# Unread TensorE products ahead of each normalisation's turns, and another place for the key turn in the fourth attention

## The chip, the cores and the metric

The program runs on 1 core of one Trainium2 chip. Its time is the device time of one execution in microseconds (us). Three executions of the kernel before took 1708.52, 1711.38 and 1714.29 us, median 1711.38 us.

## The reference, cut to what matters

The input x is 1024 tokens of 256 numbers (16 sequences of 64), with as many context tokens. Four layers follow, each an attention onto the context and a feed-forward part, and each part begins with a normalisation of every token:

```
x = x + tanh(g_xattn[i]) * attention_i(_layernorm(x), ctx)
x = x + tanh(g_ffn[i])   * ffn_i(_layernorm(x))            # i = 0..3

def _layernorm(x, axis=-1, eps=1e-05):
    return (x - mean(x)) / sqrt(var(x) + eps)
```

So there are eight normalisations. The four feed-forward parts are mixtures of experts (with a router) or gated products. The fourth attention has 16 query heads of 128 in two kinds, one half of it onto the tokens themselves and one onto the context. It rounds its inputs and its output to 8-bit floats, and normalises each head's queries and keys before the softmax:

```
q = _ln(q, qln_w, qln_b); k = _ln(k, kln_w, kln_b)     # over the 128 of a head
core = softmax(q k / sqrt(128)) v                      # and the same with qx, kx, vx of the context
out = einsum(_div_clamp_fp8(cat(core, xout), proj_smooth), wproj) * scales
```

## The kernel before

The program is written by hand, engine by engine. Each part of the network is a block in which every engine has its own instruction list; engines wait for one another by semaphores, and no engine begins a block before all have ended the one before. Nothing reorders the lists: the order of the code is the order of the queue.

**A normalisation** (`layernorm`, line 202) is one block, run eight times. VectorE (DVE) takes the statistics of the 8 token tiles in two halves (L221, L224, L227). GpSimd (POOL) takes the power -1/2 (L245; in the fourth attention, `twice=True`, a longer chain, L248 to L253). ScalarE (ACT) normalises the first four tiles (L265), VectorE the last four (L230). TensorE (PE) turns each tile by two transposes, 16 in all, into banks 0 to 3 of PSUM (`pe_transpose_tokens`, L176), and waits ahead of each tile for its normalised rows. ACT copies the four banks to `xT` (L184). Up to the first normalised tile PE has nothing to do in this block. The next block's first product is named by its line: L447 where a router follows, L1703, L2624, L2841 or L2242 in the attentions.

**The fourth attention** (`attn3`, line 2109) goes in 32 steps of one token tile and four heads each (`i`, plus four steps to drain): units 2, 0, 3, 1 of 8 tiles, of which units 2 and 3 attend to the context. The work is a pipeline over the steps. In step i PE does, in this order:

- `project(i, 0..3)`: queries (two), keys, values of tile i (L2242; for context keys and values L2237), into two banks of PSUM in turn
- `output(i-4)`: the output product of tile i-4, 16 matmuls (L2293)
- `turn(i-1, 0)`: four transposes of the normalised keys (L2251), which wait for POOL's normalisation
- `turn_probs(i-2)`: four transposes of the softmax (L2269)
- `turn(i-1, 1)`, `turn(i-1, 2)`: eight transposes of the queries (L2251); the second group uses the bank that held the keys and waits until ACT has stored them
- `values(i-2)` (L2280), which wait for ACT's copy of the turned softmax, and `scores(i-1)` (L2260), which wait for all three stores of keys and queries

ACT's list in a step ends with: copy of the values out of PSUM (L2325), sometimes scaling and splitting of weights (L2368, L2380), store of the keys `kT` (L2334), copy of the softmax `probsT` (L2344), two stores of the queries `qT` (L2334), scaling of the attention's output (L2352). VectorE begins a step with the maximum over the scores of two steps back (L2508) and takes in the output product by L2530. POOL normalises the heads (L2435, L2439).

Of the kernel before, what the change touches and what calls it, by code (L numbers as in the profile page):

```python
# [169 lines left out]
def pe_transpose_tokens(c, pe, src, ready, transposed):  # L170

    for t in range(NT):
        if ready is not None:
            pe.wait_ge(ready[t * len(ready) // NT], t % (NT // len(ready)) + 1)
        for k in range(KC):
            last = c.nc.tensor.transpose(c.psum[:, t // 2, k * 256 + t % 2 * P:k * 256 + t % 2 * P + P],  # L176
                                         src[:, t, k * P:(k + 1) * P], c.ident[:])
        last.then_inc(transposed, 1)


def act_store_transposed(c, act, dst, transposed, stored):
    for g in range(NT // 2):
        act.wait_ge(transposed, 2 * g + 2)
        c.nc.scalar.activation(dst[:, :, g * 256:(g + 1) * 256],  # L184
                               c.psum[:, g, :].rearrange("p (k n) -> p k n", k=KC), ACT.Copy).then_inc(stored, 1)
# [16 lines left out]
def layernorm(c, src, dst, dstT, eps=1e-5, clear=None, transfers=None, zeros=None, twice=False):  # L202
# [3 lines left out]
    with ExitStack() as st:  # L206
# [4 lines left out]
        with nc.Block() as block:  # L211
# [3 lines left out]
            @block.vector  # L215
            def _(dve):

                chain, v = Chain(dve, chain_s), nc.vector
                for half in halves:
                    for t in half:  # L220
                        chain.add(v.bn_stats(c.stats[:, t, :], src[:, t, :]))  # L221
                    chain.join()
                    for t in half:
                        chain.add(v.bn_aggr(c.mv[:, t, :], c.stats[:, t, :]))  # L224
                    chain.join()
                    part = slice(half[0], half[-1] + 1)
                    v.tensor_scalar(c.ve[:, part], c.mv[:, part, 1], eps, None, ALU.add).then_inc(var_ready, 1)  # L227
                dve.wait_ge(rstd_ready, 2)
                for t in halves[1]:
                    last = v.tensor_scalar(dst[:, t, :], src[:, t, :], c.mv[:, t, 0:1], c.rstd[:, t:t + 1],  # L230
                                           ALU.subtract, ALU.mult)
                    last.then_inc(late_ready, 1)
# [37 lines left out]
            if dstT is not None:  # L270
                @block.tensor
                def _(pe):
                    pe_transpose_tokens(c, pe, dst, (norm_ready, late_ready), transposed)


# [1356 lines left out]
def wait(eng, sem, value):  # L1632

    if not isinstance(value, int) or value > 0:
        eng.wait_ge(sem, value)
# [473 lines left out]
def attn3(c, before):  # L2109
# [3 lines left out]
    with ExitStack() as st:  # L2113
# [53 lines left out]
        def live(n):  # L2167
            return 0 <= n < NS
# [10 lines left out]
        def slot(n, j):  # L2179

            return 3 * (n % 2) + j
# [13 lines left out]
        with nc.Block() as block:  # L2195
# [10 lines left out]
            def _(pe):  # L2206
# [39 lines left out]
                def turn(n, j):  # L2246
                    m = 3 * n + j
                    pe.wait_ge(norm_ready, m + 1)
                    wait(pe, stored, m - 1)
                    for h in range(4):  # L2250
                        last = nc.tensor.transpose(ps[:, 2 + m % 2, h * P:(h + 1) * P],  # L2251
                                                   qs[:, slot(n, j), h * HD:(h + 1) * HD], c.ident[:])
                    last.then_inc(turned, 1)
# [31 lines left out]
                def output(n):  # L2285
                    x = n // 8
                    bank = free_ring(("F", n, 0))
                    pe.wait_ge(a_ready, n + 1)
                    if n % 8 == 0:
                        pe.wait_ge(lo_done, number[x, "p1"] + 1)  # L2290
                    for h in range(8):
                        for low in range(2):
                            last = nc.tensor.matmul(ps[:, bank, 0:HID], attnT[:, h, :], weights.wp[:, x % 2, low, h, :],  # L2293
                                                    start=h == 0 and low == 0, stop=h == 7 and low == 1)
                    last.then_inc(f_ready, 1)

                for i in range(NS + 4):
                    if live(i):
                        for j in range(4):
                            project(i, j)  # L2300
                    if live(i - 4):
                        output(i - 4)
                    if live(i - 1):
                        turn(i - 1, 0)
                    if live(i - 2):
                        turn_probs(i - 2)
                    if live(i - 1):
                        turn(i - 1, 1)
                        turn(i - 1, 2)
                    if live(i - 2):  # L2310
                        values(i - 2)
                    if live(i - 1):
                        scores(i - 1)
# [880 lines left out]
```

## Time and profile before

| what | value |
|---|---|
| runs | 1708.52, 1711.38, 1714.29 us |
| profiled execution, its own time | 1710.84 us |
| its span | 1709.1 us |
| mean granted TensorE clock | 0.866 |
| PE busy | 1429.0 us (84%) |
| DVE busy | 1043.5 us (61%) |
| ACT busy | 709.8 us (42%) |
| POOL busy | 528.9 us (31%) |
| fourth attention, with its normalisation | 1101.0 to about 1543 us of the span |

The span is what the trace covers; the execution's own time is 1.74 us longer. The page's PEclk line gives the clock that TensorE was granted in each fortieth of the span, in tenths of full speed; 1.00 is 2.4 GHz and 0.50 is 1.2 GHz. A busy share says little of a program in which the stages have different limits: for each stage one reads which engine waits for which.

### The profile page before, as it was taken

How to read it: one execution, taken by the hardware profiler on the slowest of the kernel's cores; microseconds unless marked ns; L12 is line 12 of the kernel's file. 1: busy time of each engine (PE TensorE's matmuls, PEld its weight loads, DVE VectorE, ACT ScalarE, POOL GpSimd, SP SyncE). 2: the span in 40 equal slices, each digit the busy share in tenths (PEclk: the TensorE clock that was granted, in tenths of full speed). 3: DMA queues.
4: the chain of work that ended last, by engine and by line, in shares of the span. 5: the costliest groups of instructions: out<-in, count | busy, mean ns of one | idle time of the engine just before them, and what ended most of it. 6: DMA issues, size and time to landing. Idle time of an engine off the chain costs nothing. (4 is left out here: it accounts for less than half of the span.)

```text
span 1709.1 us, 23831 instructions
## 1 busy us (share of the span) xinstructions
PE 1429.0 (84%) x7960; PEld 986.6 (58%) x7960; DVE 1043.5 (61%) x2533; ACT 709.8 (42%) x1390; POOL 528.9 (31%) x755
## 2 busy tenths in 40 slices
PE   5999996799999788766777469568899999985997
PEld 3666565455555474442333357345677778874796
DVE  4676763522222484548888442778999899883322
ACT  3454541211111131058888211157667676651110
POOL 2121210100000101011111133567878898852111
PEclk8899996799999899965555579769999999996999
DMA  5000001223223002029999745211200010003792
GB/s 210 1 0 0 0 0 39 68 86 86 86 86 92 15 1 59 19 53 180 186 187 183 205 143 168 67 37 38 63 26 26 26 38 1 2 1 142 264 320 77
DMA packets 182092, 140.31 MB, mean 82 GB/s; under 512 B 143116, under 2 KB 161388, under 8 KB 179692
## 3 DMA queue, kind: packets, MB, share of 16 engines
q1 hardware_dynamic: 175980, 105.13, 25.1%
q0 software_dynamic: 5728, 33.95, 5.7%
q8 instruction: 53, 0.87, 0.2%
q14 instruction: 43, 0.35, 0.1%
q10 hardware_dynamic: 288, 0.00, 0.0%
HBM read 94.09 MB, written 9.31 MB: 61 GB/s over the span
## 5 line engine op out<-in xcount | busy, mean ns | idle before, releaser
L2439 POOL TENSOR_SCALAR qs<-qs,neg_mean,rstdh 128x128 f32<-128x128 f32 x384 | 217.3, 583 | 3.3
L896 PE MATMUL psum<-xT,wgu 128*128 128x512 f32 x384 | 175.1, 600 | 2.2 <-PEq L842 2.2
L3033 DVE TENSOR_REDUCE m<-psum 128x1 f32<-128x1024 f32 x128 | 151.8, 1220 | 33.5 <-PE psum L2957 31.6
L3003 ACT ACTIVATE pi<-psum,nb,sq 128x1024 uint16<-128x1024 f32 x128 | 153.2, 1201 | 20.0 <-POOL nb L3021 18.8
L929 DVE TENSOR_TENSOR hT<-psum,silu 128x512 f32<-128x512 f32 x48 | 33.2, 692 | 183.6 <-ACT silu L919 183.6
L245 POOL TENSOR_TENSOR rstd<-ve,mhalf 128x4 f32<-128x4 f32 x14 | 14.4, 1027 | 392.2 <-DVE ve L227 392.2
L919 ACT ACTIVATE silu<-psum 128x512 f32<-128x512 f32 x48 | 28.7, 597 | 217.8 <-PE psum L896 217.8
L896 PEld LDWEIGHTS psum<-xT,wgu 128*128 128x128 f32 x384 | 73.8, 193 | 76.1 <-issue 73.7
L2957 PE MATMUL psum<-kT,qT 64*128 64x512 bf16 x256 | 76.9, 600 | 28.2 <-ACT pi L3003 24.8
L1959 POOL TENSOR_TENSOR rstdh<-veh,mhalf 128x4 f32<-128x4 f32 x40 | 40.3, 1008 | 185.1 <-DVE veh L1868 185.1
L176 PE MATMUL psum<-ident,norm 128*128 128x128 f32 x144 | 34.6, 431 | 75.2 <-ACT norm L265 65.9
L2435 POOL TENSOR_TENSOR rstdh<-veh,mhalf 128x12 f32<-128x12 f32 x32 | 73.7, 2303 | 62.6 <-DVE veh L2502 62.6
L907 PE MATMUL psum<-wd,hT 128*128 128x256 f32 x384 | 90.8, 379 | 0.4 <-DVE hT L934 0.4
L907 PEld LDWEIGHTS psum<-wd,hT 128*128 128x128 f32 x384 | 72.9, 190 | 30.8 <-issue 22.3
L3021 POOL TENSOR_SCALAR nb<-m,less 128x1 f32<-128x1 f32 x128 | 34.2, 267 | 178.1 <-DVE m L3033 178.1
L2488 DVE BATCH_NORM_STATS2 st<-qs 128x6 f32<-128x128 f32 x384 | 80.1, 275 | 13.8 <-ACT qs L2325 13.8
L2967 PEld LDWEIGHTS psum<-v,pT 128*128 128x128 bf16 x1024 | 37.2, 105 | 86.9 <-DMA pT<-pi 69.6
L2242 PE MATMUL psum<-wq,xq 128*128 128x512 f32 x256 | 71.4, 422 | 9.6 <-DVE xq L2464 9.3
L2293 PE MATMUL psum<-wp,attnT 128*128 128x256 f32 x512 | 74.1, 299 | 3.6 <-DVE attnT L2464 3.6
L2293 PEld LDWEIGHTS psum<-wp,attnT 128*128 128x128 f32 x512 | 67.4, 197 | 12.0 <-issue 10.2
L176 PEld LDWEIGHTS psum<-ident,norm 128*128 128x128 f32 x144 | 25.9, 217 | 83.7 <-ACT norm L265 74.0
L2325 ACT ACTIVATE qs<-psum 128x512 f32<-128x512 f32 x96 | 56.8, 601 | 41.6 <-PE psum L2242 26.7
(394 smaller groups left out, 3219.0 us busy)
## 6 DMA issues: line engine op xcount, KB each, us to landing
experts<-in_L_w SPq DMA_DIRECT2D x16, 608.0 KB, 6.5
wgu<-in_L_gu SPq DMA_DIRECT2D x30, 256.0 KB, 2.6
by_row<-L_comb SPq DMA_DIRECT2D x16, 384.0 KB, 4.3
by_row<-L_comb SPq DMA_DIRECT2D x16, 256.0 KB, 4.3
raw<-in_L_wproj SPq DMA_DIRECT2D x8, 512.0 KB, 3.6
L_outs<-xg SPq DMA_DIRECT2D x31, 128.0 KB, 3.3
wd<-in_L_dn SPq DMA_DIRECT2D x24, 128.0 KB, 2.5
L_wq<-in_L_wq SPq DMA_DIRECT2D x1, 2048.0 KB, 12.7
```

Source lines behind the costliest of these rows:

```text
L176: last = c.nc.tensor.transpose(c.psum[:, t // 2, k * 256 + t % 2 * P:k * 256 + t % 2 * P + P], src[:, t, k * P:(k + 1) * P], c.ident[:])
L896: last = nc.tensor.matmul(c.psum[:, 2 * half + side, :], wgu[:, u, k, side * P:(side + 1) * P], c.xT[:, k, half * HALF:(half + 1) * HALF], ...
L907: last = nc.tensor.matmul(c.psum[:, 4 + 2 * half + q // 2, q % 2 * HID:(q % 2 + 1) * HID], hT[:, half, q * P:(q + 1) * P], wd[:, u, :], st ...
L2242: last = nc.tensor.matmul(ps[:, bank, :], xq[:, XQ[s], k, tile], w_[:, low, k, :], start=k == 0 and low == 0, stop=k == KC - 1 and low == 1)
L2293: last = nc.tensor.matmul(ps[:, bank, 0:HID], attnT[:, h, :], weights.wp[:, x % 2, low, h, :], start=h == 0 and low == 0, stop=h == 7 and ...
L2325: nc.scalar.activation(dst, ps[:, place["P", n, j] % 2, :], ACT.Copy).then_inc(evacuated, 1)
L2435: chain.after(g.tensor_tensor(rstd[:, n % 2, :], ve[:, n % 2, :], mhalf[:], ALU.pow))
L2439: last = g.tensor_scalar(part, part, neg_mean[:, n % 2, col:col + 1], rstd[:, n % 2, col:col + 1], ALU.add, ALU.mult)
L2488: chain.add(g.bn_stats(st6[:, 4 * ((1, 2, 0)[j]) + h, :], qs[:, slot(n, (1, 2, 0)[j]), h * HD:(h + 1) * HD]))
L2957: last = nc.tensor.matmul(c.psum[:, 2 * ((i * H + h) % 3) + f, :], qT[rows, int(h % 2 != f), h // 2, i * P:(i + 1) * P], kT[rows, h, :], s ...
L3003: nc.scalar.activation(pi[:, h % RING2, :], c.psum[:, 2 * ((i * H + h) % 3):2 * ((i * H + h) % 3) + 2, :].rearrange("p b n -> p (b n)"), A ...
L3033: g.tensor_reduce(m[:, h:h + 1], c.psum[:, 2 * ((i * H + h) % 3):2 * ((i * H + h) % 3) + 2, :], XY, ALU.max).then_inc(max_ready, 1)
```

## The change

Two edits. First, `layernorm` gets a call of a new function ahead of the turns on PE: three products of the identity with 512 columns of `ctxT` (five in the fourth attention, where `twice` is true), each written to bank 7 of PSUM, which nobody reads. They wait for nothing. Second, in the fourth attention's step `turn(i-1, 0)` now stands ahead of `output(i-4)`.

```diff
@@ -176,6 +176,12 @@
+def keep_busy(c, pe, n):
+
+    for _ in range(n):
+        c.nc.tensor.matmul(c.psum[:, 7, :], c.ident[:], c.ctxT[:, 0, 0:512], start=True, stop=True)
 
@@ -270,6 +276,7 @@
             if dstT is not None:
                 @block.tensor
                 def _(pe):
+                    keep_busy(c, pe, 5 if twice else 3)
                     pe_transpose_tokens(c, pe, dst, (norm_ready, late_ready), transposed)
 
@@ -2298,10 +2305,10 @@
                     if live(i):
                         for j in range(4):
                             project(i, j)
+                    if live(i - 1):
+                        turn(i - 1, 0)
                     if live(i - 4):
                         output(i - 4)
-                    if live(i - 1):
-                        turn(i - 1, 0)
                     if live(i - 2):
                         turn_probs(i - 2)
```

The lines behind the first edit move down by 7 in the changed kernel.

The first place: PE's list at the normalisation ahead of the fourth attention (L176 is its 16 turns; `ident` is the identity, `kv` the weights for context keys and values), before:

```order
L1238 UNCONDITIONAL_BRANCH
L271 UNCONDITIONAL_BRANCH
L176 MATMUL psum<-ident,norm 128x128 x16
L211 UNCONDITIONAL_BRANCH
L2205 UNCONDITIONAL_BRANCH
L2242 MATMUL psum<-wq_426,xq 128x512 x8
L2237 MATMUL psum<-kv_305,ctxT 128x512 x4
L2242 MATMUL psum<-wq_426,xq 128x512 x8
L2237 MATMUL psum<-kv_305,ctxT 128x512 x4
```

and in the changed kernel:

```order
L277 UNCONDITIONAL_BRANCH
L184 MATMUL psum<-ctxT,ident 128x512 x5
L176 MATMUL psum<-ident,norm 128x128 x16
L217 UNCONDITIONAL_BRANCH
L2212 UNCONDITIONAL_BRANCH
L2249 MATMUL psum<-wq_426,xq 128x512 x8
L2244 MATMUL psum<-kv_305,ctxT 128x512 x4
L2249 MATMUL psum<-wq_426,xq 128x512 x8
L2244 MATMUL psum<-kv_305,ctxT 128x512 x4
L2258 MATMUL psum<-ident,qs 128x128 x12
```

Five products (L184) stand ahead of the turns, behind the block's start; nothing else moved. At the other seven normalisations three stand there.

The second place: PE's list over one step of the fourth attention in its last unit of eight tiles (`wq`, `wk`, `wv` project, `wp` is the output product's weight, `ident,qs` are turns of keys or queries, `ident,probs` the turns of the softmax), before:

```order
L2242 MATMUL psum<-wq_426,xq 128x512 x8
L2242 MATMUL psum<-wk_427,xq 128x512 x4
L2242 MATMUL psum<-wv_428,xq 128x512 x4
L2293 MATMUL psum<-wp_429,attnT 128x256 x16
L2251 MATMUL psum<-ident,qs 128x128 x4
L2269 MATMUL psum<-ident,probs 128x128 x4
L2251 MATMUL psum<-ident,qs 128x128 x8
L2280 MATMUL psum<-probsT,v 128x128 x8
L2260 MATMUL psum<-kT,qT 128x64 x8
L2242 MATMUL psum<-wq_426,xq 128x512 x8
```

and in the changed kernel:

```order
L2249 MATMUL psum<-wq_426,xq 128x512 x8
L2249 MATMUL psum<-wk_427,xq 128x512 x4
L2249 MATMUL psum<-wv_428,xq 128x512 x4
L2258 MATMUL psum<-ident,qs 128x128 x4
L2300 MATMUL psum<-wp_429,attnT 128x256 x16
L2276 MATMUL psum<-ident,probs 128x128 x4
L2258 MATMUL psum<-ident,qs 128x128 x8
L2287 MATMUL psum<-probsT,v 128x128 x8
L2267 MATMUL psum<-kT,qT 128x64 x8
L2249 MATMUL psum<-wq_426,xq 128x512 x8
```

The four key turns (x4) now stand ahead of the output product; the turns of the softmax stand right behind it. The step's other rows stand as before. It is so in each of the 28 steps that have both an output product and a key turn ahead of the drain, and in the first step of the drain.

## Rows read from the trace of the kernel before

**Rows 1.** The page: span; the clock granted to TensorE, in 40 slices.

```profile
span 1709.1 us, 23831 instructions
...
PEclk8899996799999899965555579769999999996999
```

**Rows 2.** Timeline, second normalisation: start us, us, engine line op out<-in xcount [idle before <-releaser].

```profile
273.74 1.41 DVE L221 BATCH_NORM_STATS2 stats<-resid 128x6 f32<-128x256 f32 x4 [0.90 <-PEq L98]
...
278.13 3.87 PE L176 MATMUL psum<-ident,norm 128*128 128x128 f32 x16 [5.82 <-ACT norm L265]
...
282.04 0.60 ACT L184 ACTIVATE xT<-psum 128x512 f32<-128x512 f32 x1 [0.26 <-PE psum L176]
...
282.94 7.01 PE L447 MATMUL psum<-router,xT 128*128 128x32 f32 x32 [0.94 <-PEq L211]
```

**Rows 3.** Windows there: stretch, busy PE PEld DVE ACT POOL, PEclk, DMA, GB/s.

```profile
273.70:277.43 3.73, 0.00 (x0) 0.00 (x0) 3.59 (x17) 0.00 (x0) 1.43 (x3) 1.00 0.63 174
...
277.43:280.84 3.41, 2.71 (x12) 2.10 (x13) 1.60 (x6) 3.06 (x6) 1.05 (x2) 0.50 0.90 285
```

**Rows 4.** Timeline: 512-column products, two instructions each, at half and at full clock.

```profile
24.26 3.25 PE L1703 MATMUL psum<-L_wk,src 128*128 128x512 f32 x4 [3.30 <-DVE src L1941]
...
1346.15 3.61 PE L2237 MATMUL psum<-kv,ctxT 128*128 128x512 f32 x8
```

**Rows 5.** Windows from the first of these on.

```profile
24.85:28.26 3.41, 3.41 (x6) 1.35 (x5) 0.69 (x1) 0.00 (x0) 0.00 (x0) 0.50 0.54 221
...
28.26:31.67 3.41, 3.41 (x10) 1.49 (x9) 3.23 (x16) 0.38 (x2) 1.01 (x1) 1.00 0.00 0
```

**Rows 6.** Timeline, normalisation ahead of the fourth attention.

```profile
1101.00 1.41 DVE L221 BATCH_NORM_STATS2 stats<-resid 128x6 f32<-128x256 f32 x4 [0.55 <-PEq L1238]
...
1107.75 2.17 PE L176 MATMUL psum<-ident,norm 128*128 128x128 f32 x8 [16.17 <-ACT norm L265]
```

**Rows 7.** Windows: the starts of five blocks behind a normalisation.

```profile
282.94:289.95 7.01, 7.01 (x33) 7.01 (x34) 0.17 (x1) 0.00 (x0) 0.14 (x1) 0.50 0.03 5
...
sum 29.86, PE 28.96 PEld 25.47 DVE 5.77 ACT 0.99 POOL 5.53; mean PE 5.79 PEld 5.09 DVE 1.15 ACT 0.20 POOL 1.11
```

**Rows 8.** Timeline, a step of the fourth attention's last unit.

```profile
1434.92 2.05 PE L2293 MATMUL psum<-wp,attnT 128*128 128x256 f32 x16
...
1436.81 0.60 PE L2251 MATMUL psum<-ident,qs 128*128 128x128 f32 x4
...
1437.24 0.60 PE L2269 MATMUL psum<-ident,probs 128*128 128x128 f32 x4
...
1437.45 0.78 ACT L2334 ACTIVATE kT<-psum,L_norms 128x512 f32<-128x512 f32 x1 [1.73 <-PE psum L2251]
...
1437.73 0.48 DVE L2530 SCALAR_TENSOR_TENSOR resid<-psum,out_scale,resid 128x256 f32<-128x256 f32 x1
...
1438.12 0.59 ACT L2344 ACTIVATE probsT<-psum 128x512 f32<-128x512 f32 x1
...
1438.60 1.45 ACT L2334 ACTIVATE qT<-psum,L_norms 128x512 f32<-128x512 f32 x2
...
1438.93 1.16 PE L2280 MATMUL psum<-probsT,v 64*128 64x128 f32 x16
...
1440.10 2.00 PE L2260 MATMUL psum<-kT,qT 128*128 128x64 f32 x16
...
1448.10 0.60 PE L2269 MATMUL psum<-ident,probs 128*128 128x128 f32 x4
```

**Rows 9.** Waits of DVE, 1160 to 1544 us: us in total, times, longest.

```profile
DVE mx L2508 <- PE psum L2260: 16.2, 21, 1.3
```

**Rows 10.** Timeline, first operation of four steps on DVE.

```profile
1218.74 0.69 DVE L2508 TENSOR_REDUCE mx<-psum 128x8 f32<-128x512 f32 x1 [1.31 <-PE psum L2260]
...
1369.22 0.69 DVE L2508 TENSOR_REDUCE mx<-psum 128x8 f32<-128x512 f32 x1
...
1381.62 0.69 DVE L2508 TENSOR_REDUCE mx<-psum 128x8 f32<-128x512 f32 x1 [0.17 <-PE psum L2260]
...
1518.40 0.69 DVE L2508 TENSOR_REDUCE mx<-psum 128x8 f32<-128x512 f32 x1 [0.74 <-PE psum L2260]
```

## The prediction, made before the changed kernel ran

> **What bounds the kernel now.** I read the page first. Its span is 1709.1 us and its clock line is below 9 in about half of the slices [rows 1]. So TensorE (PE) often works at half clock, and every part of the network is a chain of waits rather than one full engine. The change touches two places, and only the waits there count.
>
> The first is the normalisation. The timeline of the second one [rows 2] shows VectorE beginning at 273.74 and PE's first turn at 278.13: for 4.39 us PE has nothing. The windows [rows 3] show what its clock did: full from 273.70 to 277.43 with no PE work in it, half from 277.43 on. The 16 turns then take 3.87 us; the last copy of their results starts at 282.04, and the next block's first product at 282.94. All eight normalisations look so. PE is the engine that is waited for in the second half of the turns (ACT idles 0.26 us before the last copy), and again in the next block.
>
> The second is the step of the fourth attention. The timeline of one step [rows 8] shows PE going from one group to the next with small waits only. DVE waits for PE's scores in 21 of the steps from 1160 us on, 16.2 us in all [rows 9], and in single steps 0.17 to 1.31 us [rows 10]. So in those steps PE sets the pace and DVE follows; in the others, as at 1369.22 [rows 10], DVE is not waiting and PE has no say.
>
> **The key turn ahead of the output product.** Nothing is added. In rows 8 the softmax is turned from 1437.24. Then comes ACT: store of the keys 1437.45, copy of the softmax 1438.12, two stores of the queries 1438.60 to 1440.05; PE's scores start at 1440.10. The copy of the softmax needs the softmax's turn, which is done as the keys' turn was, 0.64 us after its start (1436.81 to 1437.45), so at 1437.88. It began at 1438.12 because the store of the keys, released only at 1437.45, occupied ACT. In the new order the keys are turned ahead of an output product that takes 1436.81 - 1434.92 = 1.89 us, and stored while it runs; ACT idled 1.73 us there. The softmax's copy then starts 0.24 us earlier, and the queries' stores behind it as before (0.48 us later), provided their turns are there. They are: PE's second group of query turns no longer waits for the keys' store. So the queries are stored by 1439.81. PE's values could begin earlier still, but the scores wait for the queries. **The step gets 0.24 us shorter**, from the softmax's turn to the scores.
>
> What is pushed back is the output product, by four turns (1437.24 - 1436.81 = 0.43 us). Behind it wait DVE's addition (L2530 at 1437.73, against an end of the product near 1437.1 now and 1437.5 then: still covered by what DVE does before) and the next step's projection, which needs its PSUM bank 4 us later. The key turn itself now waits for POOL about 2 us earlier in the step; POOL normalises a tile's keys first, and in rows 8 the keys' turn shows no idle time ahead of it, so it was waiting for PE, not for POOL; that POOL is 2 us ahead of it is my inference. If that cover went, output, softmax turn, values and scores would all wait behind it.
>
> Count: of the 21 waits of DVE [rows 9], one is ahead of the first step with an output product and one is in the drain, where PE waits for the softmax itself. The 19 left begin with that at 1218.74 and end with that at 1518.40 [rows 10]. 19 x 0.24 = 4.6 us; one of them has only 0.17 us to give (at 1381.62), so 4.5 us. The lower bound is nothing, if DVE or the pace of ACT take it back; the upper, with the 28 steps all led by PE, 6.7 us.
>
> **The unread products.** Four instructions of 512 columns, which are two float32 products, took 3.25 us [rows 4] at half clock [rows 5]: 1.6 to 1.7 us a product. Eight instructions, or four products, took 3.61 us at full clock: some 0.87 us a product. So three cost 2.6 us at full clock and 4.9 to 5.1 at half; five cost 4.3 and about 8.3. They stand in a gap of 4.39 us [rows 2], and of 6.75 us ahead of the fourth attention (1101.00 to 1107.75) [rows 6]. At full clock they are hidden wholly. At half clock throughout they would push the first turn back by about 0.6 us, of which the turns catch up some 0.2 (they waited for ACT between tiles), seven times, and by 1.6 us in the fourth attention: at most 4.5 us lost, all told.
>
> What they can bring is the clock. Rows 3 show it lost after 3.7 us of nothing; with three products at full clock, 2.6 of the 4.39 us are filled, and the longest pause is 1.8 us. Where the clock is already at half when the block starts (the fourth attention's is one), the products are longer, run straight into the turns, and are the kind of unbroken work behind which it rose elsewhere: half with PE busy throughout from 24.85 to 28.26, full from there on [rows 5]. **Turns at full clock:** the last eight take about 0.86 instead of 1.7 us, ACT's four copies come back to back, and the block ends about 0.9 us sooner: at most 7 x 0.9 + 0.7 = 7.0 us. I take 0.4 of it, 2.8 us, since it will fall again in some and some start late. **The next block:** five of them begin with PE work that others wait for, at half clock: 28.96 us of busy PE in the five windows, 7.01 of it in the second normalisation's router [rows 7]. At full clock that would be half, 14.5 us less. But there is a pause of some 2 us between turns and next product, and the router's small products are weak work. I take a quarter, 3.6 us. The bounds of both together are 21.5 us gained and 4.5 lost.
>
> Sum: 4.5 + 2.8 + 3.6 = 10.9 us off the profiled execution's 1710.84 us (span 1709.1 and 1.74 around it) gives 1699.9; its time is 0.54 us under the median of the runs, so I give **1700.4 us** for the median.
>
> Weighed against the skill: the Trainium skill, "TensorE: Matmul & The Clock Gate", section "HAM oscillation - how this bites in real kernels", holds that a burst between waits loses the full clock again, so that each burst begins cold. By that rule the products, themselves a short burst, gain nothing that lasts; the result would be the first rival's. The turns of this trace agree so far: 3.87 us of them were no lasting cure, and the router behind them ran at half [rows 7]. By the same section a gap that is kept short keeps the clock, which would be the third rival. No run yet shows which holds here.
>
> **The rivals.**
> 1. *The clock does not stay.* The products rise or hold it, it falls before the turns end, and what is gained is spent on late first turns. For it: the half-clock turns of rows 3 did not raise it. Against: the products are denser work than turns. Only the swap counts: 1711.4 - 4.5 = 1706.9 us.
> 2. *DVE takes the swap back.* Where DVE leads (1369.22) or has 0.17 us [rows 10], an earlier PE only waits; the output product's 0.43 us might reach its addition. Against: DVE's wait is 16.2 / 21 = 0.77 us in the mean [rows 9]. The swap's 4.5 us then go and the clock's 6.4 stay: 1705.0 us.
> 3. *The clock stays full through turns and next block*: 4.5 + 7.0 + 14.5 = 26 us: 1685.4 us. For it: no pause above 2 us is left. Against: the routers' light work.
> 4. *Slower: the products outlast their gap.* At blocks that begin at half clock PE stands in products when the first tile is normalised, turns, ACT's copies and the block's end queue behind it. It decides from where three products last over 4.39 us, which they do at half clock. If the clock never rises and the swap is also worth nothing there, 1711.4 + 4.5 = 1715.9 us; with the swap it is 1711.4, no change. Against: unbroken work raised the clock in rows 5.
>
> **How the numbers follow.** My forecast has 0.45 (own range 1694 to 1705), the rivals 0.24, 0.11, 0.10 and 0.10. About 0.3%, 5.1 us, is what a measurement here can tell from no change; faster by more is below 1706.2. All of the forecast and of the third rival are there, 0.08 of the first, half of the second: 0.45 + 0.10 + 0.08 + 0.05 = 0.68. Slower by more (above 1716.5) is about half of the fourth, 0.05, and the rest, 0.27, is between. The range from 1690 to 1711 leaves out the third rival's centre and the fourth's far end.
>
> **What would show it.** In the step of the fourth attention ACT's copy of the softmax should start 0.64 us after the softmax's turn (0.88 now), and scores 2.6 us after it (2.86 now); a step of the last unit should last 10.6 instead of 10.86 us (1437.24 to 1448.10 [rows 8]), and DVE's wait should shrink by 0.24. In the normalisations the granted clock should be full in the turns, the turns' four copies closer than 0.86 us, and the routers' first product should last less than 7 us in total. The first turn should come no later than 4.5 us after the statistics' start. I am wrong if the clock is at half in most turns, if the first turn comes at 5 us, or if DVE's wait has vanished while the step is as long as before.

## The result, and the profile after

The changed kernel took **1693.78 us** (median of 4 runs, 1691.02 to 1694.60) beside 1711.27 us for the kernel before (median of 4, 1708.52 to 1714.29): a ratio of **0.9892, 95% interval 0.9867 to 0.9916**, or 18.5 us (14.4 to 22.8) of 1711.3; the medians themselves differ by 17.5. The forecast was 1700.4 us in a range of 1690 to 1711. The profiled execution took 1694.6 us with a span of 1692.9; its mean granted clock is 0.878 (0.866 before).

Page of the changed kernel: span, busy time, and the granted clock in 40 slices.

```profile
span 1692.9 us, 23935 instructions
...
PE 1446.9 (85%) x8012; PEld 989.1 (58%) x8012; DVE 1036.7 (61%) x2533; ACT 708.2 (42%) x1390; POOL 530.7 (31%) x755
...
PEclk9899997799999999975555579879989999997999
```

Against [rows 1] the instructions are 104 more: 52 matmuls (26 products of two instructions: 7 x 3 and 1 x 5) and their 52 weight loads. The clock line has 14 slices below 9 (15 before): a 42 us slice is too coarse for the place. For that, the second normalisation, where [rows 2] stood. Timeline of the changed kernel (L184 is the unread products, L176 the turns, L190 the copies of their results, L454 the router):

```profile
274.34 1.40 DVE L227 BATCH_NORM_STATS2 stats<-resid 128x6 f32<-128x256 f32 x4 [0.90 <-PEq L98]
274.34 2.81 PE L184 MATMUL psum<-ctxT,ident 128*128 128x512 f32 x6 [1.42 <-PEq L98]
...
278.73 2.79 PE L176 MATMUL psum<-ident,norm 128*128 128x128 f32 x16 [1.57 <-ACT norm L271]
...
280.06 2.19 ACT L190 ACTIVATE xT<-psum 128x512 f32<-128x512 f32 x4
...
282.56 5.18 PE L454 MATMUL psum<-router,xT 128*128 128x32 f32 x32 [1.04 <-PEq L217]
```

The first turn comes 4.39 us after the statistics, as before: the products are hidden. The turns take 2.79 us (3.87 before), the four copies run as one row of 2.19 us, and the router starts 8.22 us after the statistics instead of 9.20 and takes 5.18 us instead of 7.01.

Windows of the changed kernel (columns as in [rows 3]): products and pause, turns, router; then the starts of the blocks behind the third, fifth, sixth and eighth normalisations.

```profile
274.34:278.73 4.39, 2.82 (x7) 1.03 (x7) 3.81 (x18) 0.66 (x2) 1.79 (x4) 1.00 0.60 171
278.73:282.56 3.83, 2.63 (x16) 1.70 (x17) 1.38 (x4) 3.47 (x7) 0.70 (x2) 1.00 0.66 233
282.56:287.74 5.18, 5.18 (x33) 5.18 (x34) 0.17 (x1) 0.00 (x0) 0.14 (x1) 0.69 0.04 6
590.12:593.79 3.67, 3.67 (x9) 1.76 (x10) 3.48 (x4) 1.02 (x1) 1.76 (x1) 1.00 0.00 0
725.49:732.63 7.14, 7.14 (x35) 6.22 (x36) 3.93 (x8) 0.00 (x0) 1.77 (x1) 1.00 0.01 2
959.75:963.46 3.71, 3.71 (x32) 3.62 (x32) 0.58 (x2) 0.00 (x0) 0.91 (x7) 1.00 0.76 239
1539.13:1544.69 5.56, 5.56 (x32) 5.47 (x32) 0.00 (x0) 0.00 (x0) 0.88 (x6) 0.64 0.29 101
```

The third column from the end is the clock: 1.00 in the turns, where [rows 3] had 0.50, and 1.00 to the end of the block's start in three of five.

This normalisation is the easy case, for its block starts at full clock and the products keep it. So it is at the first as well, up to the turns. At the other six, in this kernel and in the one before, the clock is at half for most of the gap (0.50 to 0.66 in the mean here), since the block starts at half or loses the clock soon after. There three products stretch to 4.3 to 5.5 us, and the clock rises while they run or just behind them. Windows of the changed kernel, fifth normalisation, products and then turns:

```profile
717.27:722.00 4.73, 4.73 (x6) 1.96 (x7) 3.81 (x18) 0.99 (x2) 2.13 (x4) 0.56 0.00 0
722.00:724.44 2.44, 2.35 (x17) 1.63 (x15) 1.38 (x4) 2.39 (x6) 0.34 (x1) 1.00 0.00 0
```

In the kernel before, the mean over the turns was 0.50 or 0.51 at all eight. Here it is 1.00 at six, 0.88 at the sixth, whose first two instructions are still at half, and 0.61 at the first, whose turns take 3.88 us as before. The five groups that [rows 7] is about, 7.01 us and these four in the kernel before, take 36.46 us together:

```profile
593.72 5.93 PE L2624 MATMUL psum<-ctxT,L_wh 128*128 128x512 f32 x8 [0.94 <-PEq L211]
...
733.33 9.57 PE L2841 MATMUL psum<-L_wq,xT 128*128 128x256 f32 x32 [0.94 <-PEq L211]
...
969.31 6.98 PE L447 MATMUL psum<-router,xT 128*128 128x16 f32 x32 [0.94 <-PEq L211]
...
1553.22 6.97 PE L447 MATMUL psum<-router,xT 128*128 128x8 f32 x32 [0.94 <-PEq L211]
```

In the changed kernel the same groups sum to 25.26 us. Where the time went, stage by stage (from the first statistics of one normalisation to those of the next; in the second to fourth columns what the trace shows locally):

| from normalisation | before | after | block to its next product | that block's start | whole stage |
|---|---|---|---|---|---|
| 1 | 261.1 | 261.3 | 0 (waits for its load) | | +0.2 |
| 2 | 310.8 | 307.6 | -0.98 | -1.83 | -3.2 |
| 3 | 60.2 | 57.0 | -0.99 | -2.26 | -3.2 |
| 4 | 79.4 | 78.4 | -0.97 | | -1.0 |
| 5 | 236.0 | 234.0 | -0.99 | -2.43 | -2.0 |
| 6 | 140.9 | 140.1 | -0.72 | -3.27 | -0.8 |
| 7 | 443.0 | 439.6 | -0.58 | (swap) | -3.4 |
| 8, to the end | 165.1 | 162.0 | -0.99 | -1.41 | -3.1 |

The stages sum to 16.5 us, and the span is 16.2 us shorter. The local gains come through whole at 2, 3, 4 and 8. At 5, 1.4 us are given back; what takes them isn't shown. At 6 the stage (the third feed-forward) lasts 137 to 144 us from kernel to kernel, in those without products too (138.9 with the swap alone), so its 4 us can't be seen there in one profile.

The step of the fourth attention, timeline of the changed kernel (L2258 turns keys or queries, L2300 is the output product, L2276 turns the softmax, L2341 stores keys or queries, L2351 copies the softmax, L2267 is the scores):

```profile
1424.51 0.60 PE L2276 MATMUL psum<-ident,probs 128*128 128x128 f32 x4
...
1425.14 0.60 ACT L2351 ACTIVATE probsT<-psum 128x512 f32<-128x512 f32 x1 [1.49 <-PE psum L2276]
...
1427.13 2.00 PE L2267 MATMUL psum<-kT,qT 128*128 128x64 f32 x16
...
1432.83 0.60 PE L2258 MATMUL psum<-ident,qs 128*128 128x128 f32 x4
...
1433.19 2.12 PE L2300 MATMUL psum<-wp,attnT 128*128 128x256 f32 x16
...
1433.53 0.77 ACT L2341 ACTIVATE kT<-psum,L_norms 128x512 f32<-128x512 f32 x1
...
1435.15 0.60 PE L2276 MATMUL psum<-ident,probs 128*128 128x128 f32 x4
```

From the softmax's turn to its copy it is 0.63 us (0.88 in [rows 8]), to the scores 2.62 (2.86), to the next softmax's turn 10.64 (10.86). The keys are stored under the output product.

### The profile page after: what moved, and what is told of

Its sections match the earlier page's. It is cut to its first block and busy times, and to the rows that moved or that the text cites. A ratio compares the mean times of both kernels' runs of the same rounds, so it can differ in the third digit from the quotient of the medians.

```text
span 1692.9 us, 23935 instructions
## 1 busy us (share of the span) xinstructions
PE 1446.9 (85%) x8012; PEld 989.1 (58%) x8012; DVE 1036.7 (61%) x2533; ACT 708.2 (42%) x1390; POOL 530.7 (31%) x755
## 5 line engine op out<-in xcount | busy, mean ns | idle before, releaser
L251 POOL TENSOR_TENSOR rstd<-ve,mhalf 128x4 f32<-128x4 f32 x14 | 14.4, 1025 | 391.2 <-DVE ve L233 391.2
L2495 DVE BATCH_NORM_STATS2 st<-qs 128x6 f32<-128x128 f32 x384 | 80.1, 275 | 14.2 <-ACT qs L2332 14.2
L2974 PE MATMUL psum<-v,pT 128*128 128x16 bf16 x1024 | 48.7, 176 | 32.8 <-DMA pT<-pi 29.8
L2300 PE MATMUL psum<-wp,attnT 128*128 128x256 f32 x512 | 73.4, 300 | 2.2 <-DVE attnT L2471 2.2
L2359 ACT ACTIVATE norm<-psum,smooth_inv 128x128 bf16<-128x128 f32 x256 | 69.5, 382 | 3.8 <-PE psum L2287 2.5
L2244 PE MATMUL psum<-kv,ctxT 128*128 128x512 f32 x128 | 62.7, 630 | 9.7 <-ACT qs L2332 9.7
## 6 DMA issues: line engine op xcount, KB each, us to landing
L_wq<-in_L_wq SPq DMA_DIRECT2D x1, 2048.0 KB, 13.4
```

Of the source, the lines that this page charges most:

```text
L2359: last = nc.scalar.activation(y[n % 2][:, h * P:(h + 1) * P].rearrange("p (r n) -> p r n", r=2), ps[:, 6:8, h * SEQ:(h + 1) * SEQ], ACT.Co ...
L2495: chain.add(g.bn_stats(st6[:, 4 * ((1, 2, 0)[j]) + h, :], qs[:, slot(n, (1, 2, 0)[j]), h * HD:(h + 1) * HD]))
L2974: last = nc.tensor.matmul(c.psum[:, 6, h * D:(h + 1) * D], pT[:, h % RING2, k * P:(k + 1) * P], v[:, k, h * D:(h + 1) * D], start=k == 0, ...
```

## The experiments

Ratios are to the kernel before, run beside it on the same chip, with their 95% interval. Edits are to the changed kernel if nothing else is said.

### The two parts apart

The products alone: the order of the output product and the key turn as before.

```diff
-                    if live(i - 1):
-                        turn(i - 1, 0)
                     if live(i - 4):
                         output(i - 4)
+                    if live(i - 1):
+                        turn(i - 1, 0)
```

> The products alone, the fourth attention's order as before. Theory A (the products give TensorE its full clock in the turns and at the start of the next block): the profiled spans from one normalisation's start to the next differ between before and the changed kernel by -3.2, -3.3, -1.0, -2.0, -0.8 and -3.1 us outside the fourth attention; about 13 us off, 1698 us, with the turns' four copies 2.2 us together and the fourth attention's steps at 10.86 us. Theory B (the swap carries most of it, the clock differences are chance of the run): less than 6 us off, 1706 or more.

Measured: 0.9922 [0.9902, 0.9941], 13.4 us (10.1 to 16.8) of 1712.5. The swap alone:

```diff
-                    keep_busy(c, pe, 5 if twice else 3)
```

> The key turn ahead of the output product alone, no products. Theory A: 0.24 us in each of 19 steps, 4.5 us off, 1707 us; the last unit's step 10.64 us; the turns of all normalisations at half clock as before. Theory B: 10 us or more off. Theory C (the waits that it makes elsewhere take it back, as DVE's 14 waits for the output product suggest): 0 to 2 us off.

Measured: 0.9973 [0.9958, 0.9989], 4.6 us (1.9 to 7.2). The product of the two ratios is 0.9895, and both together measured 0.9892, and 0.9894 [0.9874, 0.9913] when run again:

> The changed kernel once more, beside the next three on one chip. Products alone gave a ratio of 0.9922 and the swap alone 0.9973; if the two parts add up, 0.9895 or 1694.5 us. If they overlap (both shorten the same waits), 0.992 or more.

So the parts add up within their intervals of some 3 us either way. The swap alone leaves the turns as they were (its row L176 at the second normalisation has 3.88 us) and shortens the step as in the changed kernel. Timeline of the swap alone, two successive steps, 10.64 us apart:

```profile
280.08 3.88 PE L176 MATMUL psum<-ident,norm 128*128 128x128 f32 x16 [5.81 <-ACT norm L271]
...
1436.44 0.60 PE L2275 MATMUL psum<-ident,probs 128*128 128x128 f32 x4
...
1447.08 0.60 PE L2275 MATMUL psum<-ident,probs 128*128 128x128 f32 x4
```

### Is it the product's work that raises the clock, and how much of it

All of these have the order of output product and key turn as before, so they compare with the products alone. One product:

```diff
-                    keep_busy(c, pe, 5 if twice else 3)
+                    keep_busy(c, pe, 1)
```

> One product ahead of the turns in every normalisation instead of three or five, order as before. Theory A (it takes enough work to keep or raise the clock): 0.9 or 1.7 us of work leave most of the gap idle, the turns run at half clock in nearly all normalisations, within 2 us of before, 1711 us. Rival (any work at the block's start wakes the engine or its instruction fetch): most of the gain of three products stays, 1700 us.

Measured: 0.9998 [0.9985, 1.0012]: nothing. Windows of this kernel, third normalisation, ahead of and in the turns:

```profile
588.00:591.36 3.36, 1.00 (x2) 0.00 (x0) 2.82 (x16) 0.60 (x2) 1.76 (x4) 0.50 0.00 0
591.36:595.00 3.64, 3.59 (x16) 2.86 (x16) 1.38 (x4) 3.09 (x6) 0.72 (x1) 0.50 0.00 0
```

Two products (three ahead of the fourth attention):

```diff
-                    keep_busy(c, pe, 5 if twice else 3)
+                    keep_busy(c, pe, 3 if twice else 2)
```

> Two products ahead of the turns (three in the fourth attention's), order of the fourth attention as before. One product gave nothing, three gave 0.9922. Two take 1.7 us at full clock and 3.3 to 3.4 at half, of a gap of 4.39. Theory A (density over a stretch of a few us decides, so there is a threshold): where the block starts at full clock it still falls before the turns, where it starts at half two products rarely raise it; 0 to 5 us off, under half of the gain of three. Rival (each product brings its part): two thirds of the gain, 9 us off.

Measured: 0.9926 [0.9900, 0.9951], 12.7 us (8.4 to 17.1). It can't be told from three (10.1 to 16.8), nor from the rival's 9 us; the medians themselves, 1700.36 and 1695.86 us, side with three. Windows of this kernel, turns of the third and of the sixth normalisation:

```profile
586.60:589.60 3.00, 2.60 (x16) 1.65 (x16) 1.38 (x4) 2.95 (x7) 0.64 (x1) 1.00 0.00 0
...
955.90:960.30 4.40, 3.81 (x16) 2.80 (x16) 1.38 (x4) 3.59 (x7) 0.58 (x1) 0.50 0.50 196
```

In four of eight (second, third, fifth, eighth) the turns had the full clock throughout; in the fourth and sixth they had 0.56 and 0.50, in the first and seventh 0.63 and 0.70. With three products (five at the seventh) and the same order of the fourth attention, all eight had it. So theory A was right in that two can fail to raise the clock (at three of the six blocks whose gap is mostly at half), and wrong in that they lose it where the block starts at full clock (the second kept it) and in the size, under half the gain of three. The rival's two thirds stand.

The same time filled with light work, 12 products of 8 columns instead of three of 512:

```diff
-        c.nc.tensor.matmul(c.psum[:, 7, :], c.ident[:], c.ctxT[:, 0, 0:512], start=True, stop=True)
+        for m in range(4):
+            c.nc.tensor.matmul(c.psum[:, 7, 8 * m:8 * m + 8], c.ident[:], c.ctxT[:, 0, 0:8], start=True, stop=True)
```

> Instead of each product of 512 columns four products of 8 columns (12 a normalisation, 20 in the fourth attention's), which keep the engine in loading weights for about the same time (0.22 us an instruction at half clock, two to a product: 5.3 us; 2.6 at full), order as before. Theory A1 (columns streamed count for the clock): the turns run at half clock, and where the block starts at half the first turn comes 0.8 us late; no gain, 1711 to 1715 us. Theory A2 (a busy engine is enough): the same gain as three products, 1698 us.

Measured: 0.9999 [0.9983, 1.0015]. Timeline and windows of this kernel at the second normalisation, whose block starts at full clock, and windows at the third:

```profile
273.46 2.82 PE L185 MATMUL psum<-ctxT,ident 128*128 128x8 f32 x24 [1.42 <-PEq L98]
```
```profile
273.46:277.85 4.39, 2.82 (x24) 2.73 (x24) 3.81 (x18) 0.65 (x2) 1.79 (x4) 0.89 0.74 186
277.85:281.72 3.87, 3.86 (x16) 2.86 (x16) 1.39 (x4) 3.11 (x6) 0.69 (x1) 0.50 0.60 217
...
584.01:589.08 5.07, 5.07 (x24) 5.07 (x25) 3.80 (x18) 1.33 (x3) 2.48 (x4) 0.51 0.00 0
589.08:592.73 3.65, 3.65 (x17) 3.25 (x17) 1.38 (x4) 2.54 (x5) 0.00 (x0) 0.50 0.00 0
```

The second normalisation is the clean comparison: in the same gap of 4.39 us and from the same full clock, 2.82 us of light work lost it (0.50 in the turns), and 2.81 us of wide products in the changed kernel kept it (1.00). At the third, PE was busy for 5.07 of 5.07 us, the clock was at 0.51, and 0.50 in the turns behind. So it isn't the time filled, but what it is filled with, that the gain comes from. At the third the first turn also came 5.08 us after the statistics instead of 4.4, and the block's last copy 0.45 us late.

More products than fit at half clock:

```diff
-                    keep_busy(c, pe, 5 if twice else 3)
+                    keep_busy(c, pe, 8 if twice else 6)
```

> The changed kernel with 6 products instead of 3 and 8 instead of 5. Theory A: at full clock six take 5.1 us, 0.7 more than the gap of 4.39 us; where the block starts at half clock they take 6.5 to 8 us. The first turns come 0.7 to 3.5 us late, of which the turns catch up 0.5 to 1: 5 to 12 us slower than the changed kernel, still faster than or equal to before since the clock is full. Rival (more heating gives more: full clock lasts into the next block): faster than the changed kernel.

Measured: 0.9913 [0.9885, 0.9940], against 0.9894 [0.9874, 0.9913] for the changed kernel beside it: 3 us slower in the medians, with intervals that overlap and six runs spread from 1690.1 to 1702.2 us. Neither the 5 to 12 us of theory A nor the rival's gain is shown. The trace shows the price and where it falls. Timeline, fifth normalisation, whose block begins at half clock:

```profile
719.60 8.39 PE L184 MATMUL psum<-ctxT,ident 128*128 128x512 f32 x12 [7.01 <-PEq L410]
727.83 1.91 PE L176 MATMUL psum<-ident,norm 128*128 128x128 f32 x16
```

The turns queue directly behind 8.2 us of products, and the block's last copy is 3.0 us later than in the changed kernel. At the third and sixth it is 1.5 and 1.4 us later, at the seventh 0.4. Where the clock is full throughout, the turns start after 5.2 us, take about 2 us, and nothing is lost.

### Products in other places

One more behind the turns, to bridge the pause to the next block:

```diff
                     pe_transpose_tokens(c, pe, dst, (norm_ready, late_ready), transposed)
+                    keep_busy(c, pe, 1)
```

> The changed kernel, with one more product behind the turns of each normalisation. Theory A (the clock falls in the 1.9 us in which PE has nothing between turns and next block, and this costs the routers, 5.2, 3.7 and 5.6 us of matmuls against some 3.6 at full clock): one product of 0.85 us ends before ACT's copies do, the routers shorten by up to 1.5 us each, 1 to 4 us off the changed kernel. Rival (the routers' own products, 8 to 32 columns, are too light to hold the clock, whatever stands ahead): no change within 1 us. If the product outlasts ACT's copies: 0 to 1 us lost in each of eight blocks.

Measured: 0.9862 [0.9840, 0.9884], 1689.41 us, the lowest median of all. But the same line added to another kernel (below) changed nothing: 0.9883 against 0.9885. So it isn't settled that it helps the time. The traces speak for it, if weakly. Timeline of this kernel, router behind the eighth normalisation (5.56 us in the changed kernel):

```profile
1539.44 3.71 PE L455 MATMUL psum<-router,xT 128*128 128x8 f32 x32 [0.30 <-PEq L217]
```

The three routers together took 13.5, 12.4 and 11.2 us in the three profiles with a product behind the turns (this one and the last two below). In the five profiles with three products and none behind they took 12.7 to 17.3 (14.5 in the changed kernel's). The rival, that the routers are too light to hold the clock whatever stands ahead, is refuted: a router of 3.71 us had the full clock to its end. The price is that each of these blocks starts about 0.12 us later.

Six products ahead of the fourth attention's first projection:

```diff
+                keep_busy(c, pe, 6)
                 for i in range(NS + 4):
```

> The changed kernel with six more products at the start of the fourth attention's own block, where PE waits 9.3 us for the first projection's input. Theory A (the first two steps are slow since PE starts them at half clock: 24.0 us from the first projection to the first maximum on DVE, first two projections at half clock): the projection of the first two tiles is 4 us of PE time shorter, the block 1 to 3 us. Rival (there DVE's rounding and POOL's weights set the pace, PE only waits): no change within 1 us.

Measured: 0.9892 [0.9872, 0.9913]; no change, as the rival had it. Timeline of this kernel and, under it, of the changed one:

```profile
1112.27 1.15 PE L2249 MATMUL psum<-wq,xq 128*128 128x512 f32 x4 [1.27 <-DVE xq L2472]
```
```profile
1111.86 2.04 PE L2249 MATMUL psum<-wq,xq 128*128 128x512 f32 x4 [9.28 <-DVE xq L2471]
```

The first four instructions of the projection run at full clock, 1.15 instead of 2.04 us, but both wait for DVE; the first maximum comes 44.58 us after the block's start, and 44.55 in the changed kernel.

### The drain of the fourth attention

The swap's profile shows 3.4 us less over the last 16 steps (182.8 to 179.4 us, from maximum to maximum), and gives part of it back at the attention's end: in five profiles with the swap the last normalisation begins 18.1 to 18.5 us after the last maximum, in four without it 16.34 to 16.74. Timeline of PE in that drain, changed kernel, then products alone:

```profile
1518.29 2.08 PE L2287 MATMUL psum<-probsT,v 64*128 64x128 f32 x16 [0.69 <-ACT probsT L2351]
1520.29 3.63 PE L2300 MATMUL psum<-wp,attnT 128*128 128x256 f32 x16
```
```profile
1517.28 1.16 PE L2287 MATMUL psum<-probsT,v 64*128 64x128 f32 x16 [0.69 <-ACT probsT L2351]
1519.27 2.13 PE L2300 MATMUL psum<-wp,attnT 128*128 128x256 f32 x16 [0.83 <-DVE attnT L2471]
```

The same two groups take 5.7 us instead of 3.3: the clock fell there. My theory was that the order in the drain's first step does it, where the key turn waits 1.18 us for POOL and the output product, which used to fill that wait, stands behind. So that step in the order before:

```diff
-                    if live(i - 1):
+                    if live(i - 1) and i < NS:
                         turn(i - 1, 0)
                     if live(i - 4):
                         output(i - 4)
+                    if live(i - 1) and i == NS:
+                        turn(i - 1, 0)
```

> The changed kernel, but in the first step of the fourth attention's drain the output product stands ahead of the key turn again. Theory A (there PE has no projection ahead, so the key turn waits 1.18 us for POOL and the output product behind it no longer fills that time; PE's thinner work then loses the clock): the drain from the last maximum but one on is 0.3 us shorter by the order and 1.1 to 1.4 us by the clock, which does not fall 14 us ahead of the last normalisation; 1692.5 us. Rival (the clock there is chance of the run): it falls in this kernel's profile too, and the time is that of the changed kernel within 0.5 us.

Measured: 0.9885 [0.9860, 0.9911]. The theory fell. Timeline of PE in this kernel's drain:

```profile
1515.89 2.08 PE L2287 MATMUL psum<-probsT,v 64*128 64x128 f32 x16 [0.69 <-ACT probsT L2353]
1517.90 3.60 PE L2300 MATMUL psum<-wp,attnT 128*128 128x256 f32 x16
```

2.08 and 3.60 us again, and the clock fell 14.2 us ahead of the last normalisation. The median is within 0.5 us of the changed kernel's, as the rival said. Then that kernel with one product behind the turns, the addition described above:

> The kernel of the run before with one product behind the turns of each normalisation. One product behind gave 0.9862 against 0.9894 for the changed kernel, with intervals that touch. If that gain is real it comes again on top of the drain's: 0.985 or 1686 us. If it was chance: as the run before, 0.989.

Measured: 0.9883 [0.9856, 0.9910]; no gain, as expected if that of the line had been chance. And this one with unread products in the drain's pauses (`keep_busy` takes the bank as an argument):

```diff
                         turn(i - 1, 0)
+                    if i == NS + 3:
+                        keep_busy(c, pe, 2, bank=3)
                     if live(i - 4):
                         output(i - 4)
+                    if i == NS + 1:
+                        keep_busy(c, pe, 2, bank=3)
```

> The kernel with the old order in the drain and one product behind, and besides two products in the second step of the fourth attention's drain and two in its last, where PE waited 1.93 and 2.8 us, written to a bank that is free by then. Theory A: the clock no longer falls ahead of the last normalisation (it fell 3.9 us ahead of it), the last output product takes 2.1 instead of 2.7 to 3.0 us; 0.5 to 2 us less than without. Rival: the products delay the softmax's turn or the last output product by what they outlast the wait, no gain.

Measured: 0.9862 [0.9834, 0.9889], 1690.61 us beside 1694.32 for the kernel it was made from; the intervals overlap. The expectation took the fall of 3.9 us ahead from the changed kernel. In the profile of the kernel it was made from the clock fell 22 us ahead of the last normalisation and was full again 10 us later, so the place aimed at wasn't where that kernel lost it. In the profile with the products the last values take 1.16 us, but the values, scores and output product a tile earlier take 2.08, 3.67 and 3.76, and the last output product 3.15: the products didn't keep the clock through the drain. What makes it fall there stays open. That it isn't the swap's order as such is supported by two profiles with the swap (six products in each normalisation, and six ahead of the first projection) in which the clock stayed full and the drain took 15.96 us, and by one with one product and no swap in which it fell and the drain took 18.5. The kernel with the old order in the drain and one product behind also shows a short 16.1 us, but its last 16 steps took 3 us longer, the clock having fallen ahead of the last maximum.

## Why the prediction was right, and where it was off

**The direction and the mechanism were right, both parts.** The time is inside the range, on its low side, and 0.2 us below the forecast's own 1694 to 1705; the distance to 1700.4 us is in two terms of the sum. Three readings were off, though no term of the sum changes by them. The clock line has 15 of 40 slices below 9, not about half. Four products of 3.61 us are 0.90 us each, not 0.87. And not all eight normalisations look like the second: in the kernel before, only there was the clock full for most of the gap (0.92 in the mean, 0.50 to 0.72 at the others). What the prediction told first, as keeping the clock, was mostly raising it, which it told second, with the rise in [rows 5] and the fourth attention as its one place.

**The swap, 4.5 us: right.** Measured alone, 4.6 us (1.9 to 7.2). The step's arithmetic held: copy 0.63 us behind the turn (0.64 said), scores 2.62 (2.6 said), step 10.64 (10.6 said). The count of steps did less well. In the last two units 16 intervals give 3.4 us, but the steps before them gave less than the rest of the sum wanted (0.3 to 1 us, where the profiles differ by several us among themselves), and the drain took 1.4 us back in this profile. So that the time of the swap alone meets 4.5 us so closely is in part luck; its interval is 5 us wide. What was said of DVE was wrong in form. Waits of DVE in the changed kernel, 1149 to 1531 us:

```profile
DVE mx L2515 <- PE psum L2267: 14.0, 24, 1.5
DVE resid L2537 <- PE psum L2300: 8.2, 14, 2.8
```

The wait for the scores fell from 16.2 us to 14.0, not by 0.24 in each of 21 steps, and a second wait grew, that of the addition for the output product (3.6 us in three times before). I had said the addition was covered; it isn't in 14 steps. In the steps of the last unit it cost nothing: they are shorter by the 0.22 us of the chain. Over the whole attention its cost isn't shown. So the rival in which DVE takes the swap back had a true mechanism and too high a price.

**Turns at full clock, 2.8 of 7.0 us: the mis-sized share.** I took 0.4 of the upper bound. In the trace seven of eight normalisations had full clock in all or nearly all of their turns; six of the blocks with the short gap are 5.6 us shorter, with 0.6 from the fourth attention's: 6.2 us. The one loss is the first normalisation, whose turns had 0.61; what stands behind it waits for its load in any case. The median of one turn over all 144 says it in a row, of the kernel before and of the changed one (duration in ns: shortest, median, longest):

```profile
L176 PE MATMUL psum<-ident,norm x144: 272/421/478, 8.4 to 1551.9; 128*128 128x128 f32 x144
```
```profile
L176 PE MATMUL psum<-ident,norm x144: 272/273/477, 8.8 to 1537.8; 128*128 128x128 f32 x144
```

The fear that the products push the first turn out came true at the blocks that begin at half clock: 4.74 and 5.26 us after the statistics at the fifth and sixth, and 7.16 ahead of the fourth attention (4.39, 4.42 and 6.75 before). They ended sooner still. Timeline of the changed kernel, sixth normalisation:

```profile
951.25 5.46 PE L184 MATMUL psum<-ctxT,ident 128*128 128x512 f32 x6 [2.39 <-PEq L98]
...
956.50 2.15 PE L176 MATMUL psum<-ident,norm 128*128 128x128 f32 x16
```

Products of 5.46 us (I had said 4.9 to 5.1 for three at half clock) reach past the point where the turns could have started, and the turns then take 2.15 us, the fastest in this kernel, with less waiting for tiles between them. The sum had 0.2 us for this catching up, at half clock; here the last copy starts 0.74 us sooner than before although the first turn is 0.84 us late. A first turn at 5 us was named as a sign of being wrong, and it came true here: it was the wrong thing to look at.

**The next block, 3.6 of 14.5 us: the mis-sized term that matters most.** 36.46 us became 25.26, so 11.2. I took a quarter because of the pause and the routers' small products. The pause, 1.04 us of idle PE in the second normalisation's row and under 2 us from the last turn, didn't lose the clock in the profile of the changed kernel. The clock was lost within the router in two of three, some 2 us in: 0.69 and 0.64 over the whole of each, 1.00 over the third router and over both other starts. Windows of the changed kernel, first and second part of the second normalisation's router:

```profile
282.56:285.00 2.44, 2.44 (x21) 2.44 (x21) 0.17 (x1) 0.00 (x0) 0.14 (x1) 0.91 0.06 11
285.00:287.74 2.74, 2.74 (x14) 2.74 (x15) 0.00 (x0) 0.00 (x0) 0.00 (x0) 0.50 0.02 2
```

This isn't the same each time. Timeline of the second profile of the same kernel, that router:

```profile
280.54 7.01 PE L454 MATMUL psum<-router,xT 128*128 128x32 f32 x32 [0.94 <-PEq L217]
```

It ran at half again, 7.01 us. In that profile the clock had fallen within the turns, with three products ahead of them (0.85 over 3.19 us of turns): what the first rival described, at one normalisation. So 11.2 is one execution's number, and the runs say that the products alone are worth 13.4 us (10.1 to 16.8) where 6.2 + 11.2 is 17.4. The table shows 4.6 us given back in the stages of the fifth and sixth normalisations; why isn't shown. At full clock throughout the five groups would take 21.9 us (3.71 for each router, 3.67 and 7.14), so the bound of 14.5 us holds.

**The rivals.** That the clock would not stay is refuted by the products alone (0.9922), for most of the places if not for all. The Trainium skill, "TensorE: Matmul & The Clock Gate", section "HAM oscillation - how this bites in real kernels", had two rules that pointed apart: a burst between waits gains nothing lasting, and a gap that is kept short keeps the clock. The runs agree with the first for one product (0.9998). The second is borne out where the block starts at full clock: at the second normalisation the gap had a pause of 1.57 us behind three wide products, and the turns had 1.00. It isn't the whole of it: with light products the pause there was as short, and the turns had 0.50. At the six other normalisations the clock was not kept but raised. The third rival's clock held (1.00 in the turns, 1.00 in three of five starts) but its time, 1685.4 us, wasn't reached: two starts lost the clock half-way, two stages gave gains back, and so did the drain. The fourth rival's mechanism is real and was made visible by six products (first turns 1.6 to 3.5 us later than with three at four blocks); with three products it is at most 0.84 us here and paid back in the same block.

## What to carry to other kernels

If PE waits a known few microseconds in front of work that others wait for, and the trace shows that work at half clock, wide products that nobody reads are worth trying, whether the clock is lost in the wait or was at half before it. They cost nothing while they fit, and the gain here was larger in the block behind than in the one they stand in. Size them by the half-clock price, 1.6 to 1.8 us each here, and rather over than under the gap: two (3.1 to 3.8 us in a gap of 4.4) failed to give the turns the full clock at the fourth and sixth normalisation, three (up to 5.5 us) gave it there in all or nearly all of the turns, the first turn late by at most 0.84 us, and six (up to 8.4 us) made the block 3 us longer. Where two groups of one engine's list can change places, put first the one that feeds an idle engine, and look in the waits for who then waits longer for the other: here VectorE, in 14 steps instead of three.

## What the runs showed that I had not expected

- In the same gap, from full clock: 24 instructions of 8 columns kept PE busy for 2.82 us, and the granted clock was 0.50 behind them; 6 instructions of 512 columns took 2.81 us, and it was 1.00 behind them.
- At six of eight normalisations the gap itself was at half clock for the most part, and three products raised the clock by the time of the turns or just into them.
- One product of 512 columns did nothing (0.9998); two gave a time that can't be told from that of three (0.9926, 0.9922), with full clock in fewer of the turns.
- At full clock 16 turns take 2.79 us when they are fed tile by tile and 1.91 us when all tiles are ready; at half clock 3.87 and 3.65.
- The clock's course isn't the same in two executions of the same kernel (a router at 5.18 and at 7.01 us), so that a single profile misjudges a term such as this by some microseconds.
